# ScalarE's squares ahead of its centrings, the norm product ahead of the last low-rank product, and other reorderings in the opening of a pre-activation convolution

## The chip, the cores and the metric

The kernel runs on one Trainium2 chip, as one program on its 8 cores. Each core takes one image of the batch of eight; the cores exchange nothing. The metric is the device time of one launch in microseconds, that of the slowest core. Within a core, TensorE (PE) multiplies, VectorE (DVE) and ScalarE (ACT) work elementwise, GpSimd (POOL) fills constants and issues adding DMAs, and SyncE (SP) issues the loads and stores.

## The reference

For an image `x` of 256 channels of 80 x 80 pixels, a group norm without scale and offset (32 groups of 8 channels), then a 3 x 3 convolution to 256 channels with padding 1, whose filter is `W0` plus a low-rank part, and the input is added back:

```python
def _L0_conv_ref(x, W0, lora_A, lora_B):          # RANK = 8, SCALING = 2.0
    base_out = _conv(x, W0)
    A_kern = lora_A.reshape(RANK, in_ch, K, K)
    low = _conv(x, A_kern)
    delta = jnp.einsum('or,brhw->bohw', lora_B, low)
    return base_out + SCALING * delta

x = x + _L0_conv_ref(_gn(x), L0_conv_W0, L0_conv_lora_A, L0_conv_lora_B)
```

## The kernel before

The low-rank part is first merged into the filter, so that one convolution is left. The convolution is done by polynomial interpolation along the height: four output rows come from six points, and each point needs products with the three taps of the width only. The image is cut into two halves of 40 rows, the channels into two blocks `c` of 128. A unit `(s, c)` is one half with one pair of points, for channel block `c`; there are six `s`. Inputs and filters are split into an f16 high part and an f16 low part, and the products high x high, low x high and high x low are summed (`w_hi` with `hl` 0 and 1, then `w_lo`). Ten tiles of four rows make two groups `g` of five, one PSUM bank each.

The opening of each core does, side by side:

- DVE and ACT take the mean and the variance of each channel block (`take_stats` on ACT: a mean pass and a squares pass over a quarter; `take_pieces` on DVE), sum them over the groups and work out `neg_mean` and `row_scale`. `centre` adds `neg_mean` to rows of `x` in place. `start_transform` and `end_transform` make the rows of a point pair (`t_rows`), `round_hi` on ACT and `round_lo` on DVE split them into `u`.
- TensorE multiplies the ten low-rank products (L1103, in the order of `DELTA_ORDER`, each into a PSUM bank of `DELTA_BANK`), and DVE adds them to the filter with `merge(n)` (L693) in the order of `MERGE_ORDER`; `merged` counts these.
- ACT sums the filter's squares (`w_square_sum`, L476; one call for each of four transfers of the filter). When all are there TensorE adds them over the partitions with one small product, the norm product (L1108), and DVE works out `w_scale` from it (`take_w_scale`, L823 to L839). ACT then rounds the first filter part to `w_hi` (L606, L609).
- TensorE runs `WARM_PRODUCTS` products on zeros (L1113) and then the convolution (L1121).

The units of the front come in the order (1,0), (0,0), (0,1), (1,1). Unit (1,0) leaves its sums in four pairs of banks, which unit (0,0) uses again: TensorE's products of (0,0) wait until ACT has saved them (`save_part`, L552). Each engine works its list strictly in the order written, and waits on counting semaphores. The first products of unit (1,0) use banks that low-rank products were in, so they wait for merges, `n` being the product and `g` the group:

```python
if s == 1 and w is w_hi and hl == 0:
    pe.wait_ge(merged, ((4, 5, 3, 6), (7, 8, 9, 10))[g][n])
```

On DVE the order around this place is: merges 0 to 2, the transform of unit (1,0)'s first half, merges 3 and 4, `take_w_scale`, merge 5, the transform of its second half, `round_lo`, two `lo_w`, and the other merges. `lo_w` makes the low part of a filter.

## Time and profile before

| what | value |
| --- | --- |
| median of 3 runs | 186.38 us (185.74 to 186.47) |
| the profiled execution | 185.7 us, slowest core's span 183.5 us (core 5) |
| spans of the eight cores | 182.0 to 183.5 us |
| PE / DVE / ACT / POOL busy, core 5 | 94% / 85% / 52% / 10% |
| chain that ended last | PE 87%, DMA 4%, DVE 3%, ACT 2% |

The spans are measured from the core's first to its last instruction; the launch's time lies somewhat above. TensorE's granted clock has two levels, 0.50 (1.2 GHz) and 1.00 (2.4 GHz). On the odd cores the record shows both; on cores 0, 2, 4 and 6 it reads 1.00 or nearly so throughout, though the same products take there as long as on the others, so speed is read from durations as well.

### The profile page before, as it was taken

The page shows a single profiled execution, that of the slowest core. Times are in us where ns is not written, and L with a number is a line of the kernel's source. Part 1 is how long each engine was busy: PE and PEld are TensorE (multiplying, and loading weights), DVE is VectorE, ACT ScalarE, POOL GpSimd, SP SyncE. Part 2 cuts the span into 40 slices and gives each one's busy share as a digit, 9 for nine tenths or more (in the row PEclk, how much of TensorE's full clock was granted, in tenths as well). Part 3 has the DMA queues.
Part 4 walks back from the last instruction along what each step waited for, and adds up shares of the span by engine and source line. Part 5 has one row for each costly group of instructions (what it writes and reads, how often), then busy time and mean ns, then how long its engine had stood idle before and what let it go on. Part 6 is the DMA issues. An engine that isn't in the chain of part 4 may idle for free.

```text
span 183.5 us, 2374 instructions; the slowest of 8 cores (182.0 to 183.5 us)
## 1 busy us (share of the span) xinstructions
PE 171.8 (94%) x932; PEld 96.9 (53%) x932; DVE 155.1 (85%) x200; ACT 95.5 (52%) x103; POOL 18.4 (10%) x54
## 2 busy tenths in 40 slices
PE   7199899999999999999999999999999999999980
PEld 4133444554555555555555555555555555555570
DVE  3045699999989999989999999998699993988982
ACT  3496898989869759926895196210821022000000
POOL 5000001100200500303060007000000000000000
PEclk9955555999999999999999999999999999999999
DMA  5999998000090394095479803990000098000826
GB/s 170 228 304 322 319 333 287 20 2 0 0 167 8 60 196 88 7 173 103 78 97 159 105 0 53 162 145 2 0 0 0 4 405 310 0 4 0 357 84 274
DMA packets 9514, 23.04 MB, mean 126 GB/s; under 512 B 520, under 2 KB 5648, under 8 KB 9104
## 3 DMA queue, kind: packets, MB, share of 16 engines
q0 software_dynamic: 6576, 7.28, 26.2%
q1 hardware_dynamic: 2928, 15.62, 25.2%
q8 instruction: 7, 0.11, 0.2%
q14 instruction: 3, 0.02, 0.0%
HBM read 9.07 MB, written 6.55 MB: 85 GB/s over the span
## 4 chain that ended last, share of the span: by engine, by line
PE 87%; DMA 4%; DVE 3%; ACT 2%; issue 1%; SPq 0%; POOL 0%; DVEq 0%; POOLq 0%
PE ps L1121 78%; PE ps L1103 9%; DMA prod<-lora_dram 4%; DVE xs L1074 2%; ACT prod L552 2%; PE ps L1089 1%; PE ps L1108 0%; POOL prod L388 0%; ACT w_hi L606 0%; SPq L355 0%; DVEq L131 0%; SPq L356 0%; DVE lora_bound L827 0%; DVE w_inverse L837 0%; DVE w_bound L831 0%
## 5 line engine op out<-in xcount | busy, mean ns | idle before, releaser
L1121 PE MATMUL ps<-u,w_hi 128*128 128x395 f16 (+3 forms) x588 | 104.4, 333 | 0.5 <-ACT w_hi L606 0.3
L1121 PEld LDWEIGHTS ps<-u,w_hi 128*128 128x128 f16 x588 | 57.4, 99 | 43.2 <-issue 1.5
L1121 PE MATMUL ps<-u,w_lo 128*128 128x395 f16 (+3 forms) x294 | 53.6, 329 | 0.0
L1121 PEld LDWEIGHTS ps<-u,w_lo 128*128 128x128 f16 x294 | 28.6, 98 | 20.2
L908 DVE SCALAR_TENSOR_TENSOR u<-t_rows,row_scale,u 128x1600 f16<-128x1600 f32 (+1 forms) x15 | 22.9, 1546 | 3.4 <-ACT u L534 2.5
L580 ACT ACTIVATE prod<-ps,bias,evac_scale 128x800 f32<-128x800 f32 x12 | 11.8, 1014 | 25.4 <-PE ps L1121 25.4
L534 ACT ACTIVATE u<-t_rows,row_scale 128x1600 f16<-128x1600 f32 (+1 forms) x13 | 18.4, 1421 | 3.6 <-DVE t_rows L887 1.8
L1103 PE MATMUL ps<-prod 16*128 16x512 f32 (+1 forms) x20 | 16.2, 994 | 4.0 <-DMA prod<-lora_dram 4.0
L719 DVE BATCH_NORM_STATS2 stats<-xs 128x6 f32<-128x400 f32 x16 | 8.1, 564 | 9.8 <-DMA xs<-x_dram 9.8
L869 DVE SCALAR_TENSOR_TENSOR common<-xs 128x1600 f32<-128x1600 f32 (+2 forms) x13 | 15.3, 1178 | 0.2 <-ACT xs L489 0.2
L1103 PEld LDWEIGHTS ps<-prod 16*128 16x128 f32 (+1 forms) x20 | 6.1, 325 | 12.2 <-issue 5.7
L489 ACT ACTIVATE xs<-xs,neg_mean 128x1600 f32<-128x1600 f32 (+4 forms) x7 | 10.7, 1542 | 3.2 <-DVE neg_mean L758 2.3
L578 ACT ACTIVATE prod<-ps,evac_scale 128x800 f32<-128x800 f32 x4 | 3.7, 922 | 14.4 <-PE ps L1121 14.4
L934 DVE SCALAR_TENSOR_TENSOR xs<-prod,xs 128x800 f32<-128x800 f32 x12 | 11.1, 983 | 0.0
L966 DVE TENSOR_TENSOR xs<-prod,xs 128x1600 f32<-128x1600 f32 x6 | 10.7, 1818 | 0.1
L1074 DVE SCALAR_TENSOR_TENSOR xs<-ps,evac_scale,xs 128x400 f32<-128x400 f32 (+2 forms) x20 | 9.4, 542 | 0.8 <-PE ps L1121 0.8
L1064 DVE SCALAR_TENSOR_TENSOR xs<-ps,evac_scale,xs 128x800 f32<-128x800 f32 x8 | 7.9, 1045 | 1.6 <-PE ps L1121 1.5
L442 POOL DMA_DIRECT2D common<-xs x4 | 6.8, 1832 | 21.5 <-ACT common L519 21.5
L894 DVE SCALAR_TENSOR_TENSOR t_rows<-common 128x800 f32<-128x800 f32 x8 | 7.9, 987 | 0.8 <-DMA common<-xs 0.7
L887 DVE SCALAR_TENSOR_TENSOR t_rows<-xs,common 128x400 f32<-128x400 f32 (+2 forms) x9 | 8.1, 897 | 0.3
L897 DVE SCALAR_TENSOR_TENSOR t_rows<-common 128x800 f32<-128x800 f32 x8 | 7.9, 982 | 0.0
L845 DVE SCALAR_TENSOR_TENSOR w_lo<-w_full,w_scale,w_hi 128x768 f16<-128x768 f32 x8 | 7.7, 1008 | 0.0
(102 smaller groups left out, 124.1 us busy)
## 6 DMA issues: line engine op xcount, KB each, us to landing
xs<-x_dram SPq DMA_DIRECT2D x6, 800.0 KB, 14.2
out_dram<-xs SPq DMA_DIRECT2D x3, 1600.0 KB, 6.0
common<-xs POOLq DMA_DIRECT2D x4, 800.0 KB, 10.3
xs<-x_dram SPq DMA_DIRECT2D x4, 400.0 KB, 17.3
prod<-spare POOLq DMA_DIRECT2D x4, 400.0 KB, 4.8
w_full<-w0t_dram SPq DMA_DIRECT2D x2, 768.0 KB, 15.1
prod<-spare POOLq DMA_DIRECT2D x2, 768.0 KB, 8.0
out_dram<-xs SPq DMA_DIRECT2D x1, 800.0 KB, 3.6
```

The costliest lines, as they stand in the source:

```text
L489: nc.scalar.activation(rows, rows, ACT.Identity, bias=neg_mean[:, c:c + 1]).then_inc(act_centred, 1)
L534: nc.scalar.activation(flat(u[:, s % 2, c, 0, tiles_of(g)]), flat(t_rows[:, c, tiles_of(g)]), ACT.Identity, scale=row_scale[:, c:c + 1]).t ...
L580: nc.scalar.activation(dst, src, ACT.Identity, scale=evac_scale[:, j:j + 1], bias=bias[:, SHARE_OF[j], co:co + 1]).then_inc(prod_ready, 1)
L719: nc.vector.bn_stats(stats[:, c, at:at + 2, :].rearrange("p n k -> p (n k)"), quarter(c, q)[:, piece * PIECE:(piece + 1) * PIECE]).then_in ...
L869: nc.vector.scalar_tensor_tensor(out=both_points(common[:, c, tiles], k), in0=two_rows(half, c, near, tiles, k), scalar=scalar, in1=two_ro ...
L887: nc.vector.scalar_tensor_tensor(out=both_points(t_rows[:, c, tiles], k), in0=two_rows(half, c, 0, tiles, k), scalar=A2 * B2, in1=both_poi ...
L908: nc.vector.scalar_tensor_tensor(out=flat(u[:, s % 2, c, 1, tiles_of(g)]), in0=flat(t_rows[:, c, tiles_of(g)]), scalar=row_scale[:, c:c + ...
L934: nc.vector.scalar_tensor_tensor(out=y, in0=plane(part[:, co, :]), scalar=scalar, in1=y, op0=ALU.mult, op1=ALU.add).then_inc(y_done, 1)
L966: nc.vector.tensor_tensor(y, part.rearrange("p c (t w) -> p c t w", w=W), y, ALU.add).then_inc(y_done, 1)
L1074: nc.vector.scalar_tensor_tensor(out=y, in0=src, scalar=evac_scale[:, at + row:at + row + 1], in1=y, op0=ALU.mult, op1=ALU.add).then_inc(y ...
L1103: nc.tensor.matmul(ps[:, DELTA_BANK[n], 0:cols], lora[0:rows, at:at + P], lora_bb[0:rows, 0:cols], start=True, stop=True).then_inc(delta_r ...
L1121: return nc.tensor.matmul(plane(ps[:, bank_of(k, co) + bank, 0:(t1 - t0) * W])[:, :, o0:o1], w[:, ci, UNITS[s][1][k], kw, co * P:(co + 1) ...
```

## The change

ACT takes the four sums of squares before its centrings, with the root of the first statistics among them. The centring of unit half 0 (rows 22 to 42) that stood first is cut in two parts of ten rows, one ahead of the first rounding of the filter and one behind the second. TensorE's norm product stands ahead of the last low-rank product, `WARM_PRODUCTS` is 2 and not 8, and the merges' order and the counts that wait for them are others. On DVE `take_w_scale` stands ahead of three merges, one `round_lo` and two `lo_w` are earlier. `save_part` and one `round_hi` stand ahead of ACT's last statistics pass pair, no longer within it.

```diff
@@ -37,9 +37,9 @@
 DELTA_ORDER = ((0, 0), (0, 1), (0, 3), (0, 4), (0, 2), (1, 0), (1, 1), (1, 2), (1, 3), (1, 4))
 DELTA_BANK = (2, 4, 6, 0, 3, 5, 7, 1, 2, 4)
 SUMS_BEHIND = 6
-MERGE_ORDER = ((0, 0), (0, 1), (0, 3), (1, 3), (1, 4), (0, 4), (0, 2), (1, 0), (1, 1), (1, 2))
-
-WARM_BANK, WARM_PRODUCTS, WARM_COLS = 6, 8, 256
+MERGE_ORDER = ((0, 0), (0, 1), (0, 3), (0, 4), (1, 3), (1, 4), (0, 2), (1, 0), (1, 1), (1, 2))
+
+WARM_BANK, WARM_PRODUCTS, WARM_COLS = 6, 2, 256
 EARLY_BANK, EARLY_PRODUCTS = 7, 16
 W_PARTS = ((0, 6), (6, 9))
 TILE_ROWS = 4
@@ -106,9 +106,9 @@
 
 
 
-CENTRE_PARTS = (((1, 22), (22, 42)), ((0, 22), (22, 41), (0, 11), (11, 22)))
-
-ACT_CENTRES = {(1, 0, 1): 1, (0, 0, 0): 2, (0, 0, 1): 3, (0, 1, 0): 4, (0, 1, 1): 5, (1, 1, None): 7}
+CENTRE_PARTS = (((1, 22), (22, 32), (32, 42), (22, 42)), ((0, 22), (22, 41), (0, 11), (11, 22)))
+
+ACT_CENTRES = {(1, 0, 1): 2, (0, 0, 0): 3, (0, 0, 1): 4, (0, 1, 0): 5, (0, 1, 1): 6, (1, 1, None): 8}
 PRODS = 2 * NC
 PRODUCTS = [(k, co) for k in range(2) for co in range(NC)]
 LAST_PRODUCTS = [(k, co) for co in range(NC) for k in range(2)]
@@ -491,7 +491,7 @@
             def round_w(n):
                 if n < FOLDED:
 
-                    act.wait_ge(merged, (2, 6, 9, 5)[n])
+                    act.wait_ge(merged, (2, 4, 9, 6)[n])
                 else:
 
                     if n < FOLDED + 2 * NC:
@@ -589,16 +589,15 @@
             lora_square_sum(0, 0, TAPS * TAPS)
             lora_square_sum(1, TAPS * TAPS, TAPS * TAPS + 1)
             take_stats(0, 1)
-            centre(0, 0, 1)
+            w_square_sum(0, 0)
             take_root(0)
-            for part in range(2):
-                w_square_sum(0, part)
+            w_square_sum(0, 1)
+            w_square_sum(1, 0)
             act.wait_ge(scale_ready, 1)
             round_first_hi(1, 0, 0)
-            for part in range(2):
-                w_square_sum(1, part)
+            w_square_sum(1, 1)
             round_first_hi(1, 0, 1)
-            centre(1, 0, 0)
+            centre(0, 0, 1)
             act.wait_ge(w_scale_ready, 1)
 
             act.wait_ge(merged, 2)
@@ -608,9 +607,11 @@
             others = [w.rearrange("p (t n) -> p t n", t=TAPS)[:, 0:TAPS:2] for w in (w_part(w_hi, 0), g_tile(0))]
             nc.scalar.activation(others[0], others[1], ACT.Identity, scale=w_scale[:]).then_inc(whi_ready, 1)
             round_w(1)
+            centre(0, 0, 2)
+            nc.scalar.activation(evac_scale[:], evac_table[:], ACT.Identity, scale=w_power[:]).then_inc(evac_ready, 1)
+            centre(1, 0, 0)
+            centre(1, 0, 1)
             round_hi(1, 0, 1)
-            nc.scalar.activation(evac_scale[:], evac_table[:], ACT.Identity, scale=w_power[:]).then_inc(evac_ready, 1)
-            centre(1, 0, 1)
             act.wait_ge(delta_ready, NC * MERGES)
             take_stats(1, 0)
             round_w(2)
@@ -618,12 +619,10 @@
             round_hi(0, 0, 0)
             act.wait_ge(evac_ready, 1)
 
-            def amid_stats():
-                for n in range(PRODS):
-                    save_part(n)
-                round_hi(0, 0, 1)
-
-            take_stats(1, 1, amid_stats)
+            for n in range(PRODS):
+                save_part(n)
+            round_hi(0, 0, 1)
+            take_stats(1, 1)
             scale_even()
             centre(1, 1, 3)
             take_root(1)
@@ -632,7 +631,7 @@
             for k in range(2):
                 round_first_hi(0, 1, k)
             centre(0, 1, 0)
-            centre(0, 1, 1)
+            centre(0, 1, 3)
             round_hi(0, 1, 1)
             scale_odd()
             for c in range(NC):
@@ -976,15 +975,15 @@
                 merge(n)
             start_transform(1, 0, 0, 1)
             end_transform(1, 0, 0, 1)
+            take_w_scale()
             merge(3)
+            round_lo(1, 0, 0)
             merge(4)
-            take_w_scale()
             merge(5)
+            for n in range(2):
+                lo_w(n)
             start_transform(1, 0, 1)
             end_transform(1, 0, 1)
-            round_lo(1, 0, 0)
-            for n in range(2):
-                lo_w(n)
             for n in range(6, NC * MERGES):
                 merge(n)
             round_lo(1, 0, 1)
@@ -992,9 +991,9 @@
                 transform(0, 0, g)
             take_pieces(1, range(4))
             round_lo(0, 0, 0)
+            lo_w(2)
             take_pieces(1, range(4, len(DVE_PIECES[1])))
-            for n in range(2, FOLDED):
-                lo_w(n)
+            lo_w(3)
             round_lo(0, 0, 1)
             take_moments(1)
             take_scale(1, lambda: centre(1, 1, 2), lambda: start_transform(0, 1, 0, 0),
@@ -1096,17 +1095,17 @@
                     pe.wait_ge(groups_ready, P // 32)
                     group_sum(0, turn_in[:, 0:2], slice(0, 2))
                     group_sum(1, dev_in[:, 0:1], slice(2, 3))
+                if n == NC * MERGES - 1:
+                    pe.wait_ge(var_ready, 1)
+                    pe.wait_ge(squares_ready, 2 * NC + 2)
+                    nc.tensor.matmul(ps[:, NORM_BANK, NORM_COL:NORM_COL + 2 * NC + 2], ones[:], squares[:],
+                                     start=True, stop=True).then_inc(norm2_ready, 1)
                 if n >= 8:
 
                     pe.wait_ge(merged, n - 7)
                 at = 2 * m * CH + c * P
                 nc.tensor.matmul(ps[:, DELTA_BANK[n], 0:cols], lora[0:rows, at:at + P], lora_bb[0:rows, 0:cols],
                                  start=True, stop=True).then_inc(delta_ready, 1)
-
-            pe.wait_ge(var_ready, 1)
-            pe.wait_ge(squares_ready, 2 * NC + 2)
-            nc.tensor.matmul(ps[:, NORM_BANK, NORM_COL:NORM_COL + 2 * NC + 2], ones[:], squares[:],
-                             start=True, stop=True).then_inc(norm2_ready, 1)
 
             pe.wait_ge(merged, 3)
             for _ in range(WARM_PRODUCTS):
@@ -1137,7 +1136,7 @@
                         for n, (k, co) in enumerate(PRODUCTS):
                             if s == 1 and w is w_hi and hl == 0:
 
-                                pe.wait_ge(merged, ((4, 5, 3, 6), (7, 8, 9, 10))[g][n])
+                                pe.wait_ge(merged, ((5, 6, 3, 4), (7, 8, 9, 10))[g][n])
                             if (s, ci) == (0, 0) and w is w_hi and hl + g == 0:
 
                                 pe.wait_ge(part_saved, n + 1)
```

VectorE behind the transform of unit (1,0)'s first half, in the kernel before; L693 is a merge (512 columns or 256), L823 to L839 make `w_scale`, L908 is `round_lo`, L845 `lo_w`:

```order
L693 SCALAR_TENSOR_TENSOR w_full<-ps,w_full 128x512 [waits delta_ready,squares_ready]
L693 SCALAR_TENSOR_TENSOR w_full<-ps,w_full 128x256 [waits delta_ready,squares_ready]
L823 TENSOR_REDUCE w_sum<-ps 128x1 [waits norm2_ready]
L824 TENSOR_SCALAR lora_sq<-ps 128x1
L827 SCALAR_TENSOR_TENSOR lora_bound<-ps,lora_sq,eps_tiny 128x1 [waits scale_step]
L831 SCALAR_TENSOR_TENSOR w_bound<-w_sum,lora_bound 128x1 [waits scale_step]
L834 TENSOR_SCALAR w_power<-w_bound 128x1 [waits scale_step]
L837 RECIPROCAL w_inverse<-w_power 128x1 [waits scale_step]
L839 TENSOR_SCALAR w_scale<-w_inverse 128x1 [waits scale_step]
L693 SCALAR_TENSOR_TENSOR w_full<-ps,w_full 128x256 [waits delta_ready,squares_ready]
L869 SCALAR_TENSOR_TENSOR common<-xs 128x800 [waits act_centred,pads_zero]
L887 SCALAR_TENSOR_TENSOR t_rows<-xs,common 128x800 [waits base_ready]
```

The same place after the change, where the lines have moved by one:

```order
L822 TENSOR_REDUCE w_sum<-ps 128x1 [waits norm2_ready]
L823 TENSOR_SCALAR lora_sq<-ps 128x1
L826 SCALAR_TENSOR_TENSOR lora_bound<-ps,lora_sq,eps_tiny 128x1 [waits scale_step]
L830 SCALAR_TENSOR_TENSOR w_bound<-w_sum,lora_bound 128x1 [waits scale_step]
L833 TENSOR_SCALAR w_power<-w_bound 128x1 [waits scale_step]
L836 RECIPROCAL w_inverse<-w_power 128x1 [waits scale_step]
L838 TENSOR_SCALAR w_scale<-w_inverse 128x1 [waits scale_step]
L692 SCALAR_TENSOR_TENSOR w_full<-ps,w_full 128x256 [waits delta_ready,squares_ready]
L907 SCALAR_TENSOR_TENSOR u<-t_rows,row_scale,u 128x800 [waits hi_ready]
L692 SCALAR_TENSOR_TENSOR w_full<-ps,w_full 128x512 [waits delta_ready,squares_ready]
L692 SCALAR_TENSOR_TENSOR w_full<-ps,w_full 128x256 [waits delta_ready,squares_ready]
L844 SCALAR_TENSOR_TENSOR w_lo<-w_full,w_scale,w_hi 128x768 [waits whi_ready] x2
```

Three merges, (0,4), (1,3) and (1,4), now stand behind `w_scale` instead of one, with a `round_lo` between the first and the second; the second transform moves behind two `lo_w`.

TensorE from the seventh low-rank product (L1103) over the norm product (L1108) and the warm products (L1113) to the first convolution product (L1121), before:

```order
L1103 MATMUL ps<-prod 128x512 x2
L1103 MATMUL ps<-prod 128x512 [waits merged]
L1103 MATMUL ps<-prod 128x256 [waits merged]
L1108 MATMUL ps<-squares,ones 128x6 [waits squares_ready,var_ready]
L1113 MATMUL ps<-warm 128x256 [waits merged]
L1113 MATMUL ps<-warm 128x256 x7
L1121 MATMUL ps<-u,w_hi 128x400 [waits w_middle,hi_first,merged]
```

And after the change, with L1107, L1101, L1112 and L1120 for the four:

```order
L1107 MATMUL ps<-prod 128x512 x2
L1107 MATMUL ps<-prod 128x512 [waits merged]
L1101 MATMUL ps<-squares,ones 128x6 [waits squares_ready,var_ready]
L1107 MATMUL ps<-prod 128x256 [waits merged]
L1112 MATMUL ps<-warm 128x256 [waits merged]
L1112 MATMUL ps<-warm 128x256
L1120 MATMUL ps<-u,w_hi 128x400 [waits w_middle,hi_first,merged]
```

The norm product passes the last low-rank product, six warm products are gone, and the first convolution product waits for the same three semaphores, `merged` among them, now with a count of five.

ScalarE behind the first statistics, as a difference; L489 is a centring, L482 the root, L476 a sum of squares, L541 the rounding of the first rows:

```order
-L489 ACTIVATE xs<-xs,neg_mean 128x1600 [waits halo_ready,mean_ready]
+L476 ACTIVATE w_lo,squares<-w_full 128x1536 [waits w_loaded00]
 L482 ACTIVATE std<-var 128x1 [waits var_ready]
-L476 ACTIVATE w_lo,squares<-w_full 128x1536 [waits w_loaded00]
 L476 ACTIVATE w_lo,squares<-w_full 128x768 [waits w_loaded01]
+L476 ACTIVATE w_lo,squares<-w_full 128x1536 [waits w_loaded10]
 L541 ACTIVATE u<-t_rows,row_scale 128x5x80 [waits t_first,scale_ready]
-L476 ACTIVATE w_lo,squares<-w_full 128x1536 [waits w_loaded10]
 L476 ACTIVATE w_lo,squares<-w_full 128x768 [waits w_loaded11]
 L541 ACTIVATE u<-t_rows,row_scale 128x5x80 [waits t_ready]
```

The centring of 1600 elements no longer stands ahead of the root, and the second block's large sum of squares now stands ahead of the first rounding.

ScalarE at the end of unit (1,0), as a difference; L459 is the mean pass, L552 an eviction (`save_part`), L534 a `round_hi`, L464 the squares pass:

```order
 L534 ACTIVATE u<-t_rows,row_scale 128x800 [waits t_ready]
-L459 ACTIVATE prod,stats<-xs 128x1600 [waits x_loaded12,evac_ready]
-L552 ACTIVATE prod<-ps,evac_scale 128x800 [waits part_done] x4
+L552 ACTIVATE prod<-ps,evac_scale 128x800 [waits part_done,evac_ready]
+L552 ACTIVATE prod<-ps,evac_scale 128x800 [waits part_done] x3
 L534 ACTIVATE u<-t_rows,row_scale 128x800 [waits t_ready]
+L459 ACTIVATE prod,stats<-xs 128x1600 [waits x_loaded12]
 L464 ACTIVATE prod,stats<-xs,stats 128x1600 [waits rec_mean]
 L506 ACTIVATE spare<-w_full 128x1536 [waits merged]
```

The mean pass moves from ahead of the four evictions to behind them and behind the rounding.

## Rows read from the trace of the kernel before

**Rows 1.** Chain that ended last, core 5: start us, us, engine, tile, line.

```profile
20.18 6.41 PE ps L1103 x8
...
29.61 12.04 PE ps L1121 x62
...
45.12 129.81 PE ps L1121 x765
```

**Rows 2.** TensorE in order of time, core 5: start, us, [idle before <-releaser].

```profile
26.52 0.59 PE L1108 MATMUL ps<-squares,ones 128*128 128x6 f32 x2
26.97 1.87 PE L1113 MATMUL ps<-warm 128*128 128x256 f16 x8
29.09 5.94 PE L1121 MATMUL ps<-u,w_hi 128*128 128x400 f16 x24 [0.25 <-ACT w_hi L606]
...
43.00 4.83 PE L1121 MATMUL ps<-u,w_hi 128*128 128x400 f16 x24
...
55.80 4.23 PE L1121 MATMUL ps<-u,w_hi 128*128 128x400 f16 x24
```

**Rows 3.** ScalarE in order of time, core 5, 23 to 29 us.

```profile
23.10 0.61 ACT L541 ACTIVATE u<-t_rows,row_scale 128x400 f16<-128x400 f32 x1
23.62 1.47 ACT L476 ACTIVATE w_lo<-w_full 128x1536 bf16<-128x1536 f32 x1
...
25.09 0.83 ACT L476 ACTIVATE w_lo<-w_full 128x768 bf16<-128x768 f32 x1
25.82 0.18 ACT L476 ACTIVATION_READ_ACCUMULATOR w_lo<-w_full 128x1 f32 x1
...
28.44 0.51 ACT L606 ACTIVATE w_hi<-w_full,w_scale 128x256 f16<-128x256 f32 x1 [0.23 <-DVE w_scale L839]
```

**Rows 4.** SyncE's filter transfer issued at 6.6 us, core 5.

```profile
L340 SPq DMA_DIRECT2D w_full<-w0t_dram x1: 695/695/695, 6.6 to 6.6; - x1
DMA to landing us min/median/max: 16.6/16.6/16.6
```

**Rows 5.** VectorE in order of time, core 5, 28 to 36 us.

```profile
28.25 0.15 DVE L839 TENSOR_SCALAR w_scale<-w_inverse 128x1 f32<-128x1 f32 x1
28.33 0.42 DVE L693 SCALAR_TENSOR_TENSOR w_full<-ps,w_full 128x256 f32<-128x256 f32 x1
...
30.59 1.04 DVE L908 SCALAR_TENSOR_TENSOR u<-t_rows,row_scale,u 128x800 f16<-128x800 f32 x1
...
33.41 2.48 DVE L693 SCALAR_TENSOR_TENSOR w_full<-ps,w_full 128x512 f32<-128x512 f32 x4
```

**Rows 6.** TensorE by stretch, core 5: stretch, us, busy, granted clock, DMA, GB/s.

```profile
29.00:32.00 3.00, 2.88 (x9) 0.50 0.80 269
32.00:36.00 4.00, 4.00 (x24) 0.95 0.08 27
```

**Rows 7.** TensorE in order of time: core 0, core 1 (two rows), core 2.

```profile
28.31 5.04 PE L1121 MATMUL ps<-u,w_hi 128*128 128x400 f16 x24 [0.25 <-ACT w_hi L606]
...
29.91 5.17 PE L1121 MATMUL ps<-u,w_hi 128*128 128x400 f16 x24 [0.25 <-ACT w_hi L606]
...
43.05 5.10 PE L1121 MATMUL ps<-u,w_hi 128*128 128x400 f16 x24
...
29.09 6.16 PE L1121 MATMUL ps<-u,w_hi 128*128 128x400 f16 x24 [0.25 <-ACT w_hi L606]
```

**Rows 8.** ScalarE in order of time, core 5, 39 to 48 us.

```profile
39.68 1.52 ACT L459 ACTIVATE prod<-xs 128x1600 bf16<-128x1600 f32 x1
...
41.68 3.38 ACT L552 ACTIVATE prod<-ps,evac_scale 128x800 f32<-128x800 f32 x4 [0.39 <-PE ps L1121]
...
45.79 1.64 ACT L464 ACTIVATE prod<-xs,stats 128x1600 bf16<-128x1600 f32 x1
```

**Rows 9.** VectorE in order of time, core 5, 48 to 57 us.

```profile
48.22 0.39 DVE L778 BATCH_NORM_AGGREGATE turn_in<-stats 128x2 f32<-128x54 f32 x1
...
55.17 1.05 DVE L908 SCALAR_TENSOR_TENSOR u<-t_rows,row_scale,u 128x800 f16<-128x800 f32 x1 [0.70 <-ACT u L541]
```

## The prediction

> **What bounds the kernel now.** I read the chain of waits first. After 45.12 us it is one unbroken run of 765 convolution products that lasts 129.81 us [rows 1]; only the tail of DVE work follows. So nothing that other engines do after 45 us can help unless it breaks that run, and a microsecond that TensorE loses or gains ahead of it goes to the end unchanged. The question is when the convolution starts and how fast it runs through its first stretch.
>
> The chain ahead of it shows the low-rank products back to back from 20.18 us [rows 1], then the norm product, eight warm products and the first convolution product at 29.09 us [rows 2]. That first product waited 0.25 us for ScalarE's w_hi (L606), which waits for w_scale, which DVE works out from the norm product. So the start is set by norm product, w_scale, w_hi.
>
> The third thing to see is speed. The first 24 products take 5.94 us; the same 24 later take 4.23 [rows 2]. Of the 1.71 us between, 0.19 is a wait after the very first product: it starts at 29.09, the second at 29.61 [rows 1], and a product at half clock takes 0.33 (half the rate of 4.23 for 24). The other 1.52 is half clock: core 5's granted clock is 0.50 (1.2 GHz) from 29 to 32 us and 0.95 on average from 32 to 36 [rows 6], which is 0.4 us more at 0.50 and then 1.00 (2.4 GHz). 1.52 lost means 3.0 us of running at half clock, a rise at about 32.3, which is 5.3 us after the first warm product at 26.97. The other cores do the same things in the same order, warm products 2.12 us ahead of the convolution; their first 24 products take from 5.04 (core 0) to 6.16 (core 2) [rows 7]. By the same working that is a loss of 0.6 to 1.7 us and a rise 3.6 to 5.8 us after the first warm product. The fp32 products from 20.18 us on kept TensorE busy, yet the stretch behind them was still at half clock on core 5; what came before each rise was a run of f16 products.
>
> **The change part by part, on core 5.**
>
> *Squares and norm product.* ScalarE's last sums of squares now need the second filter half, whose large part lands at 6.6 + 16.6 = 23.2 us [rows 4]. From there 1.47 (the large square), 0.52 (the step from the rounding L541 to what follows it) and 0.91 (the small square with its read-out, 25.09 to 26.00) [rows 3] give 26.1. In the kernel before the squares were done at 26.0: moving centrings back gains nothing here, as the landing and not ScalarE's queue is then last. But the norm product waited for TensorE, behind the last low-rank product, until 26.52 [rows 2]; ahead of it, it starts at 26.1. Gain 0.4. Bounds: 0, if the landing is 0.4 later; 0.9, the length of the product it overtakes, if the landing is earlier. DVE, which filled that wait with two merges, now waits idle.
>
> *What DVE does behind w_scale.* The last w_scale operation moves from 28.25 to 27.85. But the two merges it overtook are still needed: the first convolution product writes the bank of the ninth low-rank product and now waits for five merges (before: four, done earlier). Behind w_scale stand merge (0,4), round_lo of the unit's first half, and only then merge (1,3), the fifth. With 0.08 us between starts (28.25, 28.33) and 0.08 overlap of neighbours, the durations 0.42, 1.04 and 2.48/4 = 0.62 [rows 5] give 27.93 + 0.42 + 1.04 + 0.62 - 0.08 = 29.9. From w_hi's end (28.44 + 0.51 = 28.95 [rows 3]) to the first product took 0.14, so the start is about 30.05 instead of 29.09: **+0.95 us**. The w_hi itself is ready by 28.6 and waits for nobody. Since its second part is then ready as well, the 0.19 us wait after the first product goes: **-0.19**. The second product's merge comes 0.35 us after the fifth, inside the first product's three matmuls.
>
> *Warm products, 8 to 2.* Norm product, last low-rank product and two warm products end at about 27.6 us; TensorE then idles 2.4 us, where before it ran the warm ones and idled 0.25. They cost nothing before (they filled a wait), so removing them saves nothing. The run of f16 products now begins with the convolution. Counting the rise from there by the eight cores' 3.6 to 5.8 us, and taking 4.1, toward the short end as the new run has no gap in it, half clock costs 2.05 us instead of 1.52: **+0.53**. Bounds: 0.6 (core 0's loss, as if the idle stretch mattered not at all) to 2.9 (5.8 halved), so -0.9 to +1.4.
>
> The Trainium skill, "TensorE: Matmul & The Clock Gate", in the section on what is actually happening in the clock gate, says that the ramp varies from run to run and that a model should not fit a count of products to it, its penalty being under 1% of a usual span. The spread of 0.6 to 1.7 us here, 0.3 to 0.9% of 183.5, agrees; by that rule the clock term would be left out and core 5's sum would be +0.76 us.
>
> *Centring in two parts, centrings later.* The second unit half needs them only when DVE comes to it, behind two w_lo roundings (1.9 us) after 30.3, so at 32.2; ScalarE has done both parts by 30.9. No cost; without that cover a part costs some 0.9 us, half of a pass like the mean pass below and a little. Behind them the four later merges (2.48 us [rows 5]) end at some 36.5; TensorE asks for the first of them about 38.
>
> *Evictions ahead of statistics.* TensorE reaches unit (0,0) at 43.00 and takes 4.83 us for 24 products, 0.60 of it waiting for the four save_part evictions [rows 2, 8]. These begin at 41.68, with the product that releases them, so on core 5 their early place gains nothing; the stall stays 0.60. On core 1 the same 24 take 5.10 [rows 7]; there 0.27 comes back. In exchange the mean pass (1.52 and its read-out, 1.7 us) moves from the hole ahead of the evictions to behind them. Its record was complete at 47.5 (45.79 + 1.64 and a read-out [rows 8]) and DVE took it at 48.22 [rows 9], so DVE is 1.0 us later against TensorE. What is late next is unit (0,1): its low part is done at 55.17 + 1.05 = 56.22 [rows 9] and wanted at 55.80 + 2.03 = 57.83 [rows 2], 1.6 us of cover. About 0.6 is left: no cost. The even filter's scaling stays behind the second pass and shifts with it, and so does GpSimd's accumulating DMA behind that; ScalarE asks for its result eight operations later, so that is covered too. No transfer of SyncE's queue moves.
>
> *Sum.* Core 5: +0.95 - 0.19 + 0.53 = +1.3, span 184.8. Core 1 (183.3) had drawn an early rise: its 5.17 us [rows 7] means a loss of 0.75, so 2.05 is +1.3 there; with 0.95 - 0.19 + 1.3 - 0.27 = +1.8 it ends at 185.1. The time is that of the slowest of eight, each with its own rise (about half a microsecond to either side), so some 185.2. The profiled execution lies 2.2 us above its span (185.7 against 183.5): 187.4. The runs' median, 186.38, is 0.7 above the profiled execution; part of that is draws of the rise that I have put in already, so I add 0.2: **187.6 us**, own range 186.7 to 188.6.
>
> **The rivals.**
> *The rise keeps its place in time* (chance 0.19). If the rise comes at 32.3 however late the convolution starts, the convolution spends 2.3 us at half clock, 1.15 lost instead of 1.52: +0.95 - 0.19 - 0.37 = +0.4, 186.1 from the profiled execution, 186.5 with half of the gap to the median. For it: core 0's rise came 1.4 us after its first convolution product. Against it: every core had run f16 products for at least 3.6 us by then. A model by the Trainium skill's rule above ("TensorE: Matmul & The Clock Gate") lands beside it, at 186.5.
>
> *The clock is already up when the convolution starts* (0.09), the one that ends faster. Place: the 2.4 idle us ahead of 30.05. If what TensorE did before counts and the idle time does not, the loss falls to 0.2 or less and the sum is +0.95 - 0.19 - 1.32 = -0.6: 185.1. It turns faster once the half-clock stretch is under 1.5 us (0.76 lost). Against it: in the kernel before all eight cores were still at half clock after the same fp32 products and eight warm ones.
>
> *The statistics come too late* (0.08). If the 0.6 us of cover in front of unit (0,1) is gone, because the evictions or DVE's pieces end later than I read, TensorE stalls there by what is missing; with 1 us, 188.6. Against it: that chain hangs on the same TensorE product as the convolution, so a late start moves both.
>
> **How the numbers follow.** My forecast has 0.64. Half a per cent, 0.9 us, is about what a measurement of this kernel can tell from no change: slower means above 187.3, faster below 185.4. Of the forecast three quarters lie above 187.3 (0.48), the rest within; with the statistics rival slower is 0.56. Within: 0.16 and the first rival's 0.19, 0.35. Faster: 0.09. The range 186.2 to 188.7 leaves out the clock-up rival (0.09), a lower part of the first and the upper end of the third.
>
> **What would show it.** After: the norm product starts as the second filter half's squares end, 0 to 0.9 us earlier; the first convolution product is released by a DVE merge (L692), not by w_hi, at about 30 us; TensorE idles some 2.4 us ahead of it; the first 24 products take 5.8 to 7 us; the first eviction of unit (1,0) waits for TensorE; aggregation of the second statistics waits for ScalarE near 50.5 us; unit (0,1) starts without a stall. I am wrong if the first product still starts by 29.2 us, or if the first 24 take about 5 us on the slowest cores.

## The result and the profile after

The changed kernel takes 187.55 us (median of 4 runs, 187.40 to 187.77), the kernel before 186.08 us (4 runs). The ratio is 1.0073 with a 95% interval of 1.0053 to 1.0093: about 1.4 us slower. 187.6 was forecast. Where a median and a ratio below don't quite agree, the ratio counts, as it leaves out executions in which one die's cores were disturbed.

The profiled execution took 187.4 us. Its cores (core: span, mean granted clock), three of eight:

```profile
core 3: 185.2 us, clock 0.926
core 4: 184.6 us, clock 0.918
...
core 7: 183.9 us, clock 0.998
```

Core 3 is the slowest, at 185.2 us, where core 5 was at 183.5. It is the one that is shown below where no other is named. The lines after the change are lower by one or so: a merge is L692, `round_lo` L907, the convolution L1120.

The chain of waits answers to [rows 1]. Start, duration, what:

```profile
28.93 1.04 DVE u L907
29.97 0.61 DVE w_full L692
...
30.63 13.14 PE ps L1120 x63
...
47.28 129.81 PE ps L1120 x765
```

The run at the end has the same 765 products and the same 129.81 us. It begins at 47.28 instead of 45.12, so all of the loss lies ahead of it. Of the 2.16 us between, 1.11 are not the change's: the low-rank factors landed that much later on core 3 than on core 5 of the kernel before, as the first low-rank product of each shows (core 5 before, core 3 after):

```profile
8.68 9.75 PE L1103 MATMUL ps<-prod 16*128 16x512 f32 x12 [3.96 <-DMA prod<-lora_dram]
...
9.79 9.75 PE L1107 MATMUL ps<-prod 16*128 16x512 f32 x12 [5.08 <-DMA prod<-lora_dram]
```

Over the eight cores that product starts at 8.5 us on average in both executions, so this is a difference between cores and not between kernels. The convolution's first product now hangs on a merge, and that on `round_lo`; `w_hi` is no longer in the chain.

TensorE in order of time answers to [rows 2]:

```profile
20.70 0.59 PE L1088 MATMUL ps<-dev_in,group_ones 128*128 128x1 f32 x2 [0.64 <-DVE dev_in L764]
...
26.78 0.59 PE L1101 MATMUL ps<-squares,ones 128*128 128x6 f32 x2
27.30 1.22 PE L1107 MATMUL ps<-prod 8*128 8x256 f32 x2
28.45 0.61 PE L1112 MATMUL ps<-warm 128*128 128x256 f16 x2
30.63 6.51 PE L1120 MATMUL ps<-u,w_hi 128*128 128x400 f16 x24 [1.57 <-DVE w_full L692]
...
45.11 4.89 PE L1120 MATMUL ps<-u,w_hi 128*128 128x400 f16 x24
...
57.97 4.23 PE L1120 MATMUL ps<-u,w_hi 128*128 128x400 f16 x24
```

The gap of 1.57 us ahead of the convolution, released by the merge, stands where 0.25 us released by `w_hi` stood. The first 24 products take 6.51 us. Two other steps are to be seen: unit (0,0) takes 4.89 for its 24 products (4.83 before), and unit (0,1), at 57.97, takes 4.23, so it does not wait.

The granted clock over the first products (stretch, length, busy, clock, DMA, GB/s), to [rows 6]:

```profile
30.50:34.00 3.50, 3.37 (x11) 0.50 0.53 203
34.00:38.00 4.00, 4.00 (x22) 0.84 0.02 4
```

0.50 through all of 30.5 to 34.0, and 0.84 on average from 34 to 38: 1.3 us more at 0.50 and then 1.00. The rise is at 35.3, which is 4.6 us after the convolution's first product. Before it was 3.2 us after it.

VectorE behind w_scale answers to [rows 5]:

```profile
28.51 0.15 DVE L838 TENSOR_SCALAR w_scale<-w_inverse 128x1 f32<-128x1 f32 x1
28.59 0.42 DVE L692 SCALAR_TENSOR_TENSOR w_full<-ps,w_full 128x256 f32<-128x256 f32 x1
28.93 1.04 DVE L907 SCALAR_TENSOR_TENSOR u<-t_rows,row_scale,u 128x800 f16<-128x800 f32 x1
29.88 1.02 DVE L692 SCALAR_TENSOR_TENSOR w_full<-ps,w_full 128x512 f32<-128x512 f32 x2
```

The last w_scale operation starts at 28.51, merge (0,4), `round_lo` and the two other merges follow without a gap, and the convolution starts 2.12 us later than that operation. Before, it started 0.84 us later (28.25 to 29.09).

To place the norm product, the interval from the second group-sum product is of use, as both follow the same waits. In the kernel before, core 5:

```profile
19.59 0.59 PE L1089 MATMUL ps<-dev_in,group_ones 128*128 128x1 f32 x2 [0.64 <-DVE dev_in L765]
```

From there the norm product came 6.93 us later (26.52), on every core within 0.01. On core 3 after the change it is 26.78 - 20.70 = 6.08. ScalarE on core 3 answers to [rows 3]:

```profile
25.25 0.84 ACT L476 ACTIVATE w_lo<-w_full 128x768 bf16<-128x768 f32 x1 [0.22 <-DMA w_full<-w0t_dram]
26.00 0.19 ACT L476 ACTIVATION_READ_ACCUMULATOR w_lo<-w_full 128x1 f32 x1
...
28.70 0.51 ACT L605 ACTIVATE w_hi<-w_full,w_scale 128x256 f16<-128x256 f32 x1 [0.17 <-DVE w_scale L838]
```

The last square still waits for its filter transfer (0.22 us), but its sum is there at 26.2 and TensorE comes to it at 26.78. So on core 3 TensorE has the last word and the gain is 0.85 us. That holds for cores 0, 3, 4 and 7; on the other four the norm product waits for the square. Here is core 1, and then the cores with the longest and the shortest first stretch (4 and 7), to [rows 7]:

```profile
26.02 0.56 PE L1101 MATMUL ps<-squares,ones 128*128 128x6 f32 x2 [0.49 <-ACT w_lo L476]
...
28.94 7.08 PE L1120 MATMUL ps<-u,w_hi 128*128 128x400 f16 x24 [1.57 <-DVE w_full L692]
...
30.10 5.60 PE L1120 MATMUL ps<-u,w_hi 128*128 128x400 f16 x24 [1.57 <-DVE w_full L692]
```

The first 24 products take 5.60 to 7.08 us over the eight cores, 6.25 on average; before they took 5.04 to 6.16, 5.52 on average.

ScalarE's evictions and VectorE's aggregation answer to [rows 8] and [rows 9]:

```profile
43.85 3.38 ACT L552 ACTIVATE prod<-ps,evac_scale 128x800 f32<-128x800 f32 x4 [2.39 <-PE ps L1120]
```

```profile
51.38 0.40 DVE L777 BATCH_NORM_AGGREGATE turn_in<-stats 128x2 f32<-128x54 f32 x1 [1.89 <-ACT prod L464]
...
58.34 1.05 DVE L907 SCALAR_TENSOR_TENSOR u<-t_rows,row_scale,u 128x800 f16<-128x800 f32 x1 [0.69 <-ACT u L541]
```

The evictions wait 2.39 us for TensorE and begin with its product, and the aggregation waits 1.89 us for the squares pass; on core 5 it was not waiting before.

### The profile page after: what moved, and what is told of

Same layout as the page of the kernel before. It is cut to its first block, busy times and chain, and to the rows that moved or that the text cites. A ratio compares the mean times of both kernels' runs of the same rounds, so it can differ in the third digit from the quotient of the medians.

```text
span 185.2 us, 2364 instructions; the slowest of 8 cores (183.3 to 185.2 us)
## 1 busy us (share of the span) xinstructions
PE 171.5 (93%) x926; PEld 96.1 (52%) x926; DVE 155.1 (84%) x200; ACT 96.1 (52%) x104; POOL 19.5 (11%) x54
## 3 DMA queue, kind: packets, MB, share of 16 engines
HBM read 9.07 MB, written 6.55 MB: 84 GB/s over the span
## 4 chain that ended last, share of the span: by engine, by line
PE 86%; DMA 4%; DVE 4%; ACT 2%; issue 1%; SPq 0%; POOL 0%; DVEq 0%; ACTq 0%; POOLq 0%
PE ps L1120 77%; PE ps L1107 8%; DMA prod<-lora_dram 4%; DVE xs L1073 2%; ACT prod L552 2%; PE ps L1088 1%; DVE u L907 1%; DVE w_full L692 0%; PE ps L1101 0%; POOL prod L388 0%; SPq L355 0%; DVEq L131 0%; SPq L356 0%; DVE lora_bound L826 0%; DVE w_inverse L836 0%
## 5 line engine op out<-in xcount | busy, mean ns | idle before, releaser
L1120 PE MATMUL ps<-u,w_hi 128*128 128x395 f16 (+3 forms) x588 | 105.0, 334 | 1.8 <-DVE w_full L692 1.6
L1120 PEld LDWEIGHTS ps<-u,w_hi 128*128 128x128 f16 x588 | 57.7, 99 | 44.9 <-issue 2.5
L1120 PE MATMUL ps<-u,w_lo 128*128 128x395 f16 (+3 forms) x294 | 53.6, 329 | 0.0
L1120 PEld LDWEIGHTS ps<-u,w_lo 128*128 128x128 f16 x294 | 28.6, 98 | 20.2
L907 DVE SCALAR_TENSOR_TENSOR u<-t_rows,row_scale,u 128x1600 f16<-128x1600 f32 (+1 forms) x15 | 23.0, 1548 | 2.4 <-ACT u L534 1.5
L1107 PE MATMUL ps<-prod 16*128 16x512 f32 (+1 forms) x20 | 16.6, 1002 | 5.1 <-DMA prod<-lora_dram 5.1
L534 ACT ACTIVATE u<-t_rows,row_scale 128x1600 f16<-128x1600 f32 (+1 forms) x13 | 18.4, 1420 | 3.7 <-DVE t_rows L896 2.7
L1107 PEld LDWEIGHTS ps<-prod 16*128 16x128 f32 (+1 forms) x20 | 6.0, 321 | 12.4 <-DMA prod<-lora_dram 5.5
L489 ACT ACTIVATE xs<-xs,neg_mean 128x800 f32<-128x800 f32 (+5 forms) x8 | 10.9, 1382 | 0.2 <-DVE neg_mean L779 0.2
```

What stands on the lines that cost most here:

```text
L489: nc.scalar.activation(rows, rows, ACT.Identity, bias=neg_mean[:, c:c + 1]).then_inc(act_centred, 1)
L534: nc.scalar.activation(flat(u[:, s % 2, c, 0, tiles_of(g)]), flat(t_rows[:, c, tiles_of(g)]), ACT.Identity, scale=row_scale[:, c:c + 1]).t ...
L907: nc.vector.scalar_tensor_tensor(out=flat(u[:, s % 2, c, 1, tiles_of(g)]), in0=flat(t_rows[:, c, tiles_of(g)]), scalar=row_scale[:, c:c + ...
L1107: nc.tensor.matmul(ps[:, DELTA_BANK[n], 0:cols], lora[0:rows, at:at + P], lora_bb[0:rows, 0:cols], start=True, stop=True).then_inc(delta_r ...
L1120: return nc.tensor.matmul(plane(ps[:, bank_of(k, co) + bank, 0:(t1 - t0) * W])[:, :, o0:o1], w[:, ci, UNITS[s][1][k], kw, co * P:(co + 1) ...
```

## The experiments

The theory was that the change costs twice: the convolution waits for a merge that now stands behind `round_lo`, and the clock rises later, as the run of f16 products starts later. Rival 1: the six warm products are the whole loss. Rival 2: the late statistics are. Rival 3, later: the place of the norm product is worth nothing, or its full time. All ratios are to the kernel before run on the same chip; a difference to the changed kernel is one between two such ratios, taken apart, and is known to about 0.5 us.

**Warm products alone, in the kernel before.**

```diff
-WARM_BANK, WARM_PRODUCTS, WARM_COLS = 6, 8, 256
+WARM_BANK, WARM_PRODUCTS, WARM_COLS = 6, 2, 256
```

> The kernel before with 2 warm products in place of 8 and nothing else. Theory (late start by the fifth merge, +0.95 us, and a later rise of the clock, +0.5 us): the first convolution product still starts 0.84 us after the last w_scale operation, as in the kernel before, but the run of f16 products begins with it, so the first 24 products take 5.6 to 7 us instead of 5.0 to 6.2; time +0.5 us over the kernel before, 186.6 us (+0.3 to +0.9). Rival 1 (the warm products are the whole loss): +1.4 us, 187.5. Rival 2 (the late statistics pass is the loss): no change, 186.1.

Measured: 186.84 us, ratio 1.0040 (1.0026 to 1.0055), +0.7 us. TensorE on core 6 and core 7, the longest and the shortest of the eight:

```profile
28.92 7.24 PE L1121 MATMUL ps<-u,w_hi 128*128 128x400 f16 x24 [1.53 <-ACT w_hi L606]
...
28.66 5.90 PE L1121 MATMUL ps<-u,w_hi 128*128 128x400 f16 x24 [1.53 <-ACT w_hi L606]
```

The release is `w_hi` as before, and the start is 0.84 us behind w_scale as before (on core 5, 28.02 to 28.86); only the idle time ahead of it (1.53) and the 24 products (5.90 to 7.24) are longer. So the later rise alone costs 0.7 us, half of the loss. Rivals 1 and 2 both miss.

**Eight warm products in the changed kernel.** The same line the other way.

> The changed kernel with 8 warm products again. Theory: the eight end before the fifth merge releases the convolution, so its start stays where the change put it, and the rise comes earlier by about the 2 us by which the f16 run begins earlier, though with a short idle gap in it; first 24 products 5 to 6.2 us; time -0.5 us against the changed kernel, 187.0 us (186.7 to 187.3). Rival 1: -1.4 us, 186.1. Rival 2: no change, 187.5.

Measured: 186.44 us, ratio 1.0016 (0.9999 to 1.0033), 1.1 us below the changed kernel by the ratios. The start stays with the merge; the 24 products take 5.18 to 6.32 (cores 0 and 3):

```profile
29.99 6.32 PE L1120 MATMUL ps<-u,w_hi 128*128 128x400 f16 x24 [0.29 <-DVE w_full L692]
...
29.80 5.18 PE L1120 MATMUL ps<-u,w_hi 128*128 128x400 f16 x24 [0.29 <-DVE w_full L692]
```

The direction is the theory's, the size is twice what I had put, and near rival 1's -1.4. Taken alone this run would have made rival 1 look good.

**The two merges ahead of `round_lo`, in the changed kernel.**

```diff
             merge(3)
-            round_lo(1, 0, 0)
             merge(4)
             merge(5)
+            round_lo(1, 0, 0)
```

> The changed kernel with merges 4 and 5 of VectorE ahead of round_lo of unit (1,0), first half, instead of behind it. Theory: the fifth merge ends 0.96 us earlier against w_scale, the convolution starts 0.96 us earlier, the rise moves with it, and the time falls by 0.9 to 1.0 us, to 186.6 us. round_lo is then done some 1 us after the start of the convolution and is wanted 2 to 4 us after it, so no new wait. Rival 1: no change, 187.5, as the rise would stay where it is and eat the gain by half at most (187.1). Rival 2: no change, 187.5.

Measured: 186.24 us, ratio 1.0011 (0.9998 to 1.0025), 1.15 us below the changed kernel. The gap falls from 1.57 to 0.61 us, that is the 0.96 expected, and the 24 products take 5.79 to 6.96 (cores 2 and 6):

```profile
28.14 6.96 PE L1120 MATMUL ps<-u,w_hi 128*128 128x400 f16 x24 [0.60 <-DVE w_full L692]
...
28.99 5.79 PE L1120 MATMUL ps<-u,w_hi 128*128 128x400 f16 x24 [0.61 <-DVE w_full L692]
```

Their average in this one execution is 6.55 us, against 6.25 in the changed kernel's. That the rise moves with the start, and that the whole of the 0.96 comes back, is therefore read from the times (twelve runs), and only as closely as those allow. Rival 1 (no change, or 0.4 us) falls. With either edit undone most of the loss is gone, which the next runs explain.

**The statistics as before, in the changed kernel.** `take_stats(1, 1, amid_stats)` in place of the evictions, the rounding and then `take_stats(1, 1)`.

> The changed kernel with the mean pass of ScalarE's last statistics ahead of the four evictions again, as in the kernel before. Theory: the mean pass fills an idle stretch of ScalarE, the evictions begin with the product that releases them as now, VectorE's aggregation comes some 1.7 us earlier and finds no taker: no change, 187.5 us (within 0.2). Rival 1: no change. Rival 2 (the late statistics are the loss): -1.4 us, 186.1.

Measured: ratio 1.0068 (1.0044 to 1.0092), the same as the changed kernel. VectorE's aggregation on core 5 waits 0.41 us, where it waited 2.22 on that core in the changed kernel (1.89 on core 3):

```profile
48.84 0.40 DVE L779 BATCH_NORM_AGGREGATE turn_in<-stats 128x2 f32<-128x54 f32 x1 [0.41 <-ACT prod L464]
```

It comes earlier and nobody takes it. Rival 2 falls.

**The change's merges alone, in the kernel before.**

```diff
-            merge(3)
-            merge(4)
             take_w_scale()
+            merge(3)
+            round_lo(1, 0, 0)
+            merge(4)
             merge(5)
```

with `round_lo` gone from its later place and the counts changed to match.

> The kernel before with the change's order of merges and of VectorE alone: w_scale ahead of three merges, round_lo between the first and the second, the counts that wait for them to match; norm product, warm products and ScalarE as before. Theory: the norm product stays behind the last low-rank product, w_scale comes when it came, and the convolution waits 1.3 us longer, for the fifth merge; the 0.19 us wait goes; the eight warm products end 1.5 us ahead of the start. Time +1.1 to +1.6 us over the kernel before, 187.2 to 187.7. Rival 1 (the loss in the change is the six warm products that went): no change, 186.1, or at most +0.5 by the idle gap in the run.

Measured: ratio 1.0100 (1.0070 to 1.0130), +1.9 us (1.3 to 2.4). The start explains 1.28 us of it (10.78 us behind the second group-sum product, 9.50 before), the interval's lower end. TensorE on cores 4 and 6:

```profile
29.85 5.52 PE L1121 MATMUL ps<-u,w_hi 128*128 128x400 f16 x24 [1.53 <-DVE w_full L693]
...
30.36 7.10 PE L1121 MATMUL ps<-u,w_hi 128*128 128x400 f16 x24 [1.53 <-DVE w_full L693]
```

Eight warm products ran, yet the 24 products take 5.52 to 7.10 us, 6.34 on average, as with two (5.90 to 7.24 and 6.55 in the first run, 5.60 to 7.08 and 6.25 in the changed kernel). With the idle stretch of 1.53 us behind them, nothing of their worth is to be seen; the next run tests this. If it is so, this is why the parts don't add up: the late merge costs its 1.28 us, and in a kernel with eight warm products it also costs what these were worth.

**The same with 14 warm products**, which fill that idle time.

> The kernel before with the change's order of merges and of VectorE (188.3 to 188.5 us with 8 warm products, 1.5 us of idle TensorE behind them) and 14 warm products, which fill that idle time. Theory a (a gap in the run of f16 products throws away what ran ahead of it): the start of the convolution stays, 1.3 us later than in the kernel before, but the rise comes some 2.5 us after it instead of 4.3; time -0.7 to -1.0 us, 187.5 us. Theory b (the late start itself costs 2.2 us by what it does to other engines later): no change, 188.4 us.

Measured: 186.77 us, ratio 1.0054 (1.0040 to 1.0067), 0.86 us less: theory a. The run adds six products and closes the gap in one, so it does not tell the two apart; for the gap alone there is the pair with eight products each, 5.91 us on average with 0.29 us of idle time (in the changed kernel) and 6.34 with 1.53. TensorE on core 0, and on core 7 with its warm products and unit (0,0):

```profile
29.29 4.82 PE L1121 MATMUL ps<-u,w_hi 128*128 128x400 f16 x24 [0.25 <-DVE w_full L693]
...
27.62 3.15 PE L1113 MATMUL ps<-warm 128*128 128x256 f16 x14
31.03 4.24 PE L1121 MATMUL ps<-u,w_hi 128*128 128x400 f16 x24 [0.26 <-DVE w_full L693]
...
44.04 5.16 PE L1121 MATMUL ps<-u,w_hi 128*128 128x400 f16 x24 [0.64 <-ACT prod L552]
```

The 24 products take 4.24 to 4.82 us: on core 7 the clock is up at the first of them. The eight cores gain 1.7 us there on average (6.3 to 4.6), but the time falls by half of that. The last row tells why: TensorE comes early to unit (0,0) and waits 0.64 us, and 0.93 more within the 24 products, for evictions that stand behind ScalarE's mean pass.

**That, with the evictions ahead of the statistics.**

> The run with the change's merges and 14 warm products, and also the four evictions and one rounding of ScalarE ahead of the last statistics pair, as in the change. In the run without this (186.77 us) TensorE reached unit (0,0) early and then waited for evictions that stood behind the mean pass: 24 products took 5.16 us there after a wait of up to 0.64. Theory: the evictions begin with the product that releases them, the stall falls to 0.66, time -0.5 to -1.0 us, 186.0 us. Rival 2 (late statistics stall unit (0,1), whose cover shrinks as TensorE comes earlier): no gain, 186.8.

Measured: 186.26 us, ratio 1.0023 (1.0010 to 1.0035), 0.6 us less. The first stretch and unit (0,0) on the slowest core, core 1:

```profile
30.27 5.41 PE L1119 MATMUL ps<-u,w_hi 128*128 128x400 f16 x24 [0.25 <-DVE w_full L691]
...
43.66 4.89 PE L1119 MATMUL ps<-u,w_hi 128*128 128x400 f16 x24
```

The 24 products of unit (0,0) take 4.89 us, without a gap ahead. So this part of the change does something, once TensorE is early enough to need it. The first stretch takes 4.24 to 5.41 us here, so 14 warm products do not bring the clock up in time on every core.

**The same part alone, in the kernel before.**

> The kernel before with the four evictions and one rounding ahead of the last statistics pair, and nothing else. Theory: on the slowest cores the evictions already begin with the product that releases them, so no change, 186.1 us (185.8 to 186.3); the 24 products of unit (0,0) take 4.9 us on every core instead of 4.83 to 5.17. Rival 2: slower by up to 1.4 us.

Measured: 186.20 us, ratio 1.0004 (0.9989 to 1.0020): no change, as TensorE is not early there.

**The norm product behind the last low-rank product, in the changed kernel.**

```diff
-                if n == NC * MERGES - 1:
-                    pe.wait_ge(var_ready, 1)
-                    pe.wait_ge(squares_ready, 2 * NC + 2)
-                    nc.tensor.matmul(ps[:, NORM_BANK, NORM_COL:NORM_COL + 2 * NC + 2], ones[:], squares[:],
...
+            pe.wait_ge(var_ready, 1)
+            pe.wait_ge(squares_ready, 2 * NC + 2)
+            nc.tensor.matmul(ps[:, NORM_BANK, NORM_COL:NORM_COL + 2 * NC + 2], ones[:], squares[:],
```

> The changed kernel with the norm product behind the last low-rank product again, w_scale and merges in the change's order. Theory: the norm product starts 0.4 us later where the filter's landing had the last word and 0.85 us later where TensorE had it; the convolution follows by the same, and the rise with it: +0.4 to +0.9 us, 188.2 us. Rival 3 (the norm product's place is worth nothing, since the landing has the last word everywhere): no change, 187.55.

Measured: 188.01 us, ratio 1.0111 (1.0095 to 1.0127), 0.7 us above the changed kernel. Norm product and first convolution product on core 1:

```profile
26.94 0.59 PE L1107 MATMUL ps<-squares,ones 128*128 128x6 f32 x2
...
30.79 6.75 PE L1120 MATMUL ps<-u,w_hi 128*128 128x400 f16 x24 [2.81 <-DVE w_full L692]
```

So the early norm product is a gain, of the size of the interval it saves (0.3 to 0.85 us by core), and the change without it would have lost 2.1 us. Rival 3's "worth nothing" falls. The convolution starts 10.77 us behind the second group-sum product here, as in the run with the merges alone, with 2 warm products where that had 8 and 1.53 us of idle time. The ratios of the two, 1.0111 and 1.0100, can't be told apart: a second sign that the eight did no more than two.

**The norm product alone, in the kernel before**, with w_scale behind the fourth merge and 4 warm products, as there is no time for more.

> The kernel before with the norm product ahead of the last low-rank product, w_scale behind the fourth merge instead of the fifth, and 4 warm products, as the time for eight is gone. Theory: w_scale and with it the convolution's start come 0.4 us earlier, but the run of f16 products begins 0.6 us later, behind the last low-rank product, which costs 0.3 us of the later rise: nearly even, 185.9 us (185.6 to 186.4). Rival 3 (an earlier w_scale is worth its full time): -0.4 to -0.5 us, 185.6. Rival 1 (warm products alone decide): +0.5 us, 186.6.

Measured: 186.41 us, ratio 1.0006 (0.9989 to 1.0023): no change that can be told. The norm product waits for the square on all eight cores here, 6.57 us behind the second group-sum product on core 1 (25.90 against 19.33), 0.36 earlier than in the kernel before:

```profile
25.90 0.56 PE L1102 MATMUL ps<-squares,ones 128*128 128x6 f32 x2 [0.43 <-ACT w_lo L476]
...
28.50 6.67 PE L1121 MATMUL ps<-u,w_hi 128*128 128x400 f16 x24
```

The start gains that, and the 24 products take longer, 6.16 us on average against 5.52: the last low-rank product now stands between the norm product and the warm ones, and there are four of these and not eight. Those two were not run apart. Rival 3's "full time" falls for the norm product as it can be moved here, with the cut in warm products that the move brings.

This run shows one more thing. ScalarE works in its old order here, and on seven cores its squares follow one another without a wait for the filter, so its queue has the last word, at 6.56 us. With the change's order the norm product came at 6.07 on four cores.

**Two tries for a version faster than both.** The changed kernel with the merges ahead of `round_lo` and 4 warm products; and with merge (1,3) in VectorE's idle time ahead of w_scale, the old merge order and 4 warm products.

> The changed kernel with merges 4 and 5 ahead of round_lo and 4 warm products instead of 2. Theory: against the run with the merges alone (186.24) the start stays, two more warm products fill 0.43 of the 0.6 idle us, and the run begins 1.2 us earlier without a long gap: -0.2 to -0.5 us, 185.9 us. Rival 1: about the same, -0.3. If the gap in the run was of no account: 186.2.

> The changed kernel with the merges in the order of the kernel before, merge (1,3) in VectorE's idle time ahead of w_scale, the other two and then round_lo behind it, and 4 warm products. Theory: the first product waits for w_hi again, 0.84 us behind w_scale's last operation, 1.3 us earlier than in the changed kernel and 0.4 earlier than before; the run of f16 products begins some 0.6 us later than before. Time 185.8 us (185.5 to 186.2), the earliest of all. Rival 2 (the late statistics pass is a loss): it stays above the kernel before, as it keeps that pass.

Measured: 186.14 us, ratio 0.9998 (0.9980 to 1.0015), and 186.34 us, ratio 1.0014 (0.9996 to 1.0033). Neither can be told from the kernel before. Cores 5 and 6 of the first, and the slowest core of the second:

```profile
29.34 5.08 PE L1120 MATMUL ps<-u,w_hi 128*128 128x400 f16 x24 [0.18 <-DVE w_full L692]
...
29.23 6.13 PE L1120 MATMUL ps<-u,w_hi 128*128 128x400 f16 x24 [0.19 <-DVE w_full L692]
```

```profile
29.87 6.94 PE L1120 MATMUL ps<-u,w_hi 128*128 128x400 f16 x24
```

In the first the 24 products take 5.08 to 6.13 us with 0.18 us idle ahead. In the second the gap is gone, but in the profiled execution (187.11 us) a core with a late start and a late rise (6.94 us) decides. It seems that the earlier norm product is spent on a run of warm products that begins later; no run shows that by itself.

## Why the prediction was right, and where its steps were off

- **What bounds it.** Right: the run behind the front is the same 129.81 us, and the loss stands ahead of it.
- **Squares and norm product, 0.4 us.** The step failed on half of the cores: "the landing and not ScalarE's queue is then last" holds on cores 1, 2, 5 and 6 (gain 0.3 to 0.4), on the others TensorE still had the last word and the gain is 0.85, near the upper bound that I had kept. Undoing this one edit cost 0.7 us, so as a term it was mis-sized by about 0.3. "Moving centrings back gains nothing here" failed on those four cores too: with ScalarE's old order the norm product came at 6.56 us and with the new at 6.07, so about 0.5 us of the 0.85 needs the new order.
- **The fifth merge, start later by 0.95.** The mechanism and the releaser are as forecast. From w_scale to the start it is 2.12 us where my working had 2.20 (27.85 to 30.05). With the larger gain ahead of it the start, counted from the second group-sum product, came 0.4 to 1.0 us later (core 3: 9.93 against 9.50), not 0.95 on all, and 0.65 on average. By the letter the sign of being wrong, a start by 29.2 us, was met on core 4 (28.94). Its low-rank factors had landed early, and its start is late all the same, by 0.42 us when counted from the second group-sum product.
- **The wait after the first product, -0.19.** Right: the second product follows the first with no gap.
- **Idle time, 2.4 us.** 1.57. The last low-rank product in its new place took 1.15 us to the first warm one (27.30 to 28.45), where I had 0.9, and the warm pair itself 0.61. No term of the sum hung on it.
- **Later rise, +0.53 on core 5.** The value that I took for the new loss, 2.05 us, is the average of the eight cores (6.25 - 4.23 = 2.02). The spread is 1.4 to 2.85. Against the average before (5.52 - 4.23 - 0.19 = 1.10) it is +0.9. The warm products alone cost 0.7 in the kernel before. "They cost nothing before, so removing them saves nothing" is right as far as it goes. The Trainium skill, "TensorE: Matmul & The Clock Gate", in the section on what is actually happening in the clock gate, puts the ramp's penalty at under 1% of a typical span. The kernel before agrees on all cores but not with room (0.6 to 1.7 us of some 183); the changed kernel does not, with 1.4 to 2.85 us, 1.1% of 185.2 on average. The change in this term is more than half of the loss. The sum without it misses the measured 187.55: it is 186.5 as the prediction has it, and 186.8 with half of the gap to the median, which the prediction added for the rival beside it and left out here.
- **Slowest of eight.** 185.2 was worked out and measured, on a core that I had not named. That sum holds errors that cancel. The forecast for core 1, whose second group-sum product was the latest before, comes to a start at 30.86 and 6.28 us for the 24 products; core 3, the latest after, had 30.63 and 6.51. That the time was met to 0.1 us is luck. On the average of the eight cores, the start gives +0.65, the first 24 products +0.73 and those of unit (0,0) -0.10, together 1.3 us, which is what the spans gained (182.94 to 184.24). By the prediction's terms the same sum is some 1.6 (0.95 - 0.19 + 0.95 and half of 0.27 back), so its start was sized 0.3 too large.
- **Evictions and statistics.** Right on the slowest cores: no gain and almost no cost. Unit (0,0) takes 4.89 us on all eight cores, where before it took 4.83 on four and 5.10 to 5.17 on the others, so core 1's 0.27 came back as 0.21. The aggregation waits for ScalarE, and unit (0,1) is not stalled: its low part is done at 59.39, and wanted at 57.97 + 2.03 = 60.00, 0.6 us of cover, as worked out.
- **Centrings.** No cost, as forecast: on core 3 ScalarE ends the second part at 31.5 us, and VectorE comes to it at 32.67 without a wait.
- **The expectations behind it** were too small for three runs (8 warm products in the changed kernel, merges alone in either kernel), though the last two by no more than the uncertainty: I treated start and rise as separate terms, while the late start also spoils the warm products ahead of it.

- **The rivals.** "The rise keeps its place in time" falls with the change itself, where the start came later and the first 24 products took longer (6.25 us on average against 5.52) and not less, and with the merges ahead of `round_lo`, which gave back 1.15 us. "The clock is already up" falls with the first stretch of every core after the change (5.60 us at least, where full clock takes 4.23). "The statistics come too late" falls with the 0.6 us of cover and the run that put them back.

What stays open: the new order of ScalarE's squares was not run alone, nor was the centring in two parts; what is said of them above is read from traces. Why cores that do the same work draw first stretches as far apart as 5.60 and 7.08 us is not shown. And the single runs with either edit undone fit the account less well than the rest: by the averages of their profiled executions they should keep 0.6 us (merges) and 0.9 us (8 warm products) of the loss, and by their times they keep 0.2 and 0.3.

## What to carry to other kernels

A value that comes earlier is worth nothing if its consumer waits for something else that was moved behind it: list all that the first instruction of the bound engine waits for, and see which is last after the change. In this kernel, filler products on TensorE showed a gain when they ran up to the real work with a gap of 0.3 us or less, and none with 1.5 us, so a change that delays the start should refill the gap. And where eight cores each draw their own rise of the clock, size the term from the slowest of eight and not from the profiled core.

## What the runs showed of the hardware

In these executions the convolution ran the less at half clock, the more f16 products ran up to it with little idle time behind them. First 24 products, shortest and longest of eight cores and their average, one execution each; the averages of the two kernels marked * hold the wait of 0.19 us behind the first product:

| kernel | warm products, idle behind them | first 24, us | average |
| --- | --- | --- | --- |
| before, merges moved, evictions ahead | 14, 0.25 us or a little more | 4.24 to 5.41 | 4.51 |
| before, merges moved | 14, 0.25 us | 4.24 to 4.82 | 4.62 |
| before* | 8, 0.25 us | 5.04 to 6.16 | 5.52 |
| changed, 8 warm | 8, 0.29 us | 5.18 to 6.32 | 5.91 |
| changed, merges moved, 4 warm | 4, 0.18 us | 5.08 to 6.13 | 5.74 |
| before, merges moved | 8, 1.53 us | 5.52 to 7.10 | 6.34 |
| changed, merges moved | 2, 0.61 us | 5.79 to 6.96 | 6.55 |
| changed | 2, 1.57 us | 5.60 to 7.08 | 6.25 |
| before, 2 warm* | 2, 1.53 us | 5.90 to 7.24 | 6.55 |

The order is not strict: the spread between cores is larger than the steps between neighbouring rows. But 14 products stand apart, and eight followed by 1.5 us of idle time did no more than two that can be told. I had not expected a gap of that length to cost all of it. The fp32 low-rank products, which kept TensorE busy for some 18 us ahead of them, did not raise the clock: on core 3 after the change it reads 0.50 in every stretch from 8 to 34 us. And the granted clock in the record is no guide on every core: in the profiled execution after the change cores 0, 1, 6 and 7 read 0.997 to 1.0 on average, though their first 24 products took 5.60 to 6.47 us, as on the others.
